# A recommendation tower (third-order feature crosses and a three-layer top) on one core: the set-up of the weights in front of tile 0 and the top layers of the last two tiles

**Profile.** One profiled execution on the slowest core, in us unless ns is written; L12 is line 12 of the kernel. 1 busy time (PEld: TensorE's weight loads), 2 busy tenths in 40 slices (PEclk: granted clock), 3 DMA queues, 4 the chain that ended last, 5 costly groups with the idle time before them and its releaser, 6 DMA issues.

```text
span 478.5 us, 11222 instructions
## 1 busy us (share of the span) xinstructions
PE 441.9 (92%) x4338; PEld 411.9 (86%) x4338; DVE 329.4 (69%) x482; ACT 311.5 (65%) x800; POOL 325.8 (68%) x330
## 2 busy tenths in 40 slices
PE   5566589899999999999999999999999999999986
PEld 2223488799999999999999999999999999999985
DVE  6197899687786959594959496958778595935000
ACT  5157679685757576766666675858575766666632
POOL 5777887777777777777777777777777777760000
PEclk9977799899999999999999999999999999999999
DMA  8831002121212112121202020202111121110000
GB/s 201 227 78 20 10 12 48 14 56 15 53 15 44 25 19 47 17 49 13 54 12 54 12 54 12 54 14 51 14 38 27 20 46 17 16 14 8 1 8 0
DMA packets 25158, 17.83 MB, mean 37 GB/s; under 512 B 11481, under 2 KB 22576, under 8 KB 25136
## 3 DMA queue, kind: packets, MB, share of 16 engines
q1 hardware_dynamic: 12480, 11.97, 9.1%
q0 software_dynamic: 10432, 5.36, 8.6%
q10 hardware_dynamic: 2224, 0.21, 0.4%
HBM read 15.71 MB, written 0.01 MB: 33 GB/s over the span
## 4 chain that ended last, share of the span: by engine, by line
PE 85%; ACT 7%; SPq 3%; DMA 2%; issue 2%; DVE 2%; ACTq 0%
PE bank L582 25%; PE bank L615 23%; PE bank L568 15%; PE bank L596 7%; PE bank L640 6%; PE bank L630 3%; PE bank L631 3%; ACT blockdiag_sb L792 2%; DMA top_activations_sb<-w_top_in 2%; ACT shared_sb L878 2%; PE bank L543 1%; SPq L440 1%; PE bank L648 1%; DVE blockdiag_sb L905 1%; SPq L442 1%
## 5 line engine op out<-in xcount | busy, mean ns | idle before, releaser
L519 POOL DMA_INDIRECT embedding_sb<-tbl,idx_all_sb x326 | 325.6, 999 | 102.9 <-issue 99.0
L615 PE MATMUL bank<-sums_sb,shared_sb 128*128 128x128 f32 x1024 | 118.1, 276 | 0.0
L615 PEld LDWEIGHTS bank<-sums_sb,shared_sb 128*128 128x128 f32 x1024 | 115.6, 192 | 2.6 <-issue 2.6
L911 DVE TENSOR_TENSOR one_hot_sb<-lookup_ids_sb,bank 125x2048 bf16<-125x2048 int32 (+1 forms) x30 | 115.1, 3878 | 0.0
L778 ACT ACTIVATE sums_sb<-bank 128x432 f32<-128x432 f32 x128 | 68.0, 531 | 51.2 <-PE bank L582 49.0
L582 PE MATMUL bank<-blockdiag_sb,products_sb 128*128 128x108 f32 x512 | 66.1, 283 | 0.0
L582 PE MATMUL bank<-blockdiag_sb,shared_sb 128*128 128x108 f32 x512 | 66.0, 283 | 0.0
L582 PEld LDWEIGHTS bank<-blockdiag_sb,products_sb 128*128 128x128 f32 x512 | 61.4, 196 | 0.0
L582 PEld LDWEIGHTS bank<-blockdiag_sb,shared_sb 128*128 128x128 f32 x512 | 61.2, 196 | 0.0
L568 PEld LDWEIGHTS bank<-blockdiag_sb,products_sb 128*80 128x80 f32 x512 | 41.3, 155 | 7.7 <-ACT blockdiag_sb L792 6.0
L568 PE MATMUL bank<-blockdiag_sb,products_sb 128*80 128x44 f32 x512 | 42.0, 246 | 5.9 <-ACT blockdiag_sb L792 5.9
(11 more groups left out here) (63 smaller groups left out, 484.0 us busy)
## 6 DMA issues: line engine op xcount, KB each, us to landing
lookup_ids_sb<-ids_lookup SPq DMA_DIRECT2D x15, 384.0 KB, 3.6
embedding_sb<-tbl,idx_all_sb POOLq DMA_INDIRECT x326, 2.4
sums_sb<-w2t SPq DMA_DIRECT2D x1, 1152.0 KB, 9.9
w_top_sb<-w_top_in SPq DMA_DIRECT2D x2, 512.0 KB, 6.5
sums_sb<-gram_sb SPq DMA_DIRECT2D x64, 16.0 KB
blockdiag_sb<-tbl SPq DMA_DIRECT2D x4, 156.2 KB
sums_sb<-gram_sb SPq DMA_DIRECT2D x32, 8.0 KB
sums_sb<-w2t SPq DMA_DIRECT2D x1, 384.0 KB, 6.2
```

The costliest lines, as they stand in the source:

```text
L519: pool.indirect_dma_start(out=E[u][:, f * K:(f + 1) * K], out_offset=None, in_=tables[f], in_offset=bass.IndirectOffsetOnAxis(ap=idx_all[: ...
L615: mm = pe.matmul(z, V[rows, s, :], T[rows, s, COLS[u]], start=n in (0, Z2_SLABS), stop=n in (Z2_SLABS - 1, NS - 1))
L911: dve.tensor_tensor(one_hot[:, c:c + m * n, :].rearrange("p (f c) b -> p f c b", f=m), ids_sb[u][0:LR, i:i + m, :].unsqueeze(2).broadcast_ ...
```

**Starting point.**

| what | value |
|---|---|
| median time (three executions) | 481.92 us |
| time of the profiled execution | 480.32 us |
| span of its profile | 478.5 us |
| TensorE matmul busy | 441.9 us (92%) |
| VectorE busy | 329.4 us (69%) |
| ScalarE busy | 311.5 us (65%) |
| GpSimd busy | 325.8 us (68%) |
| mean granted TensorE clock | 0.975 of full speed |

**Reference program.**

```python
e = jnp.stack([tbl_f[ids[:, f]] for f in range(26)], axis=1)      # 2048 x 26 x 32
def cin_layer(x_prev, x0, W, b):
    return jnp.einsum('bik,bjk,hij->bhk', x_prev, x0, W) + b[None, :, None]
x1 = cin_layer(e, e, W1, b1)                                      # W1: 128 x 26 x 26
x2 = cin_layer(x1, e, W2, b2)                                     # W2: 128 x 128 x 26
z = jnp.sum(jnp.concatenate([x1, x2], axis=1), axis=-1)           # 2048 x 256
h = jnp.concatenate([z, dense_ctx], axis=1)                       # 2048 x 272
h = jnp.maximum(h @ W_top1 + b_top1, 0.0)                         # 512 wide
h = jnp.maximum(h @ W_top2 + b_top2, 0.0)                         # 256 wide
y = h @ W_top3                                                    # 2048 x 1
```

**Change tried.** In the set-up, VectorE no longer adds the three terms. The own term goes into the PSUM banks of the weights as matmuls of the packed W1 with W2 itself (own_terms, part of turned_terms). The two permuted terms are copied, not added: one into the slabs SP (role 0, by ScalarE for fields 10 and up, by VectorE for the rest) and one into the slabs SM (role 1, by VectorE), and TensorE turns and adds both by matmuls with the identity, accumulating in PSUM (turned_terms). V1 has 260 or 288 columns per j where it had 453, and is made in another order of j. The slabs' transposing and scaling stands in front of tile 0 where it stood behind it, and VectorE scales two of the eight groups of four slabs. ScalarE rounds the parts of the dense inputs and tables behind the V1 copies where it did so between them. The constants are loaded ahead of the lookup tables. The block-diagonal of odd tiles is zeroed by VectorE where ScalarE did it.

At the end, the top1 products of tile 14 stand between the octets of tile 15 where they stood behind them, top3 is two matmuls with W_top3 where VectorE weighted and added h2 and a matmul with ones followed, and its result has a bank of its own. In z_sums the slabs of XYC come behind the ten slabs of the first fields.

```diff
...
-        W2_PARTS = ((0, 2), (2, 8), (8, F))
+        W2_PARTS = ((X, X + 2), (X + 2, Y), (Y, F), (C, X))
+        V1_ORDER = [j for part in W2_PARTS for j in range(*part)]
...
-        SLABS = [*range(S_1 + 1 + X, NS), *range(S_XYC, S_G), *range(S_1 + 1, S_1 + 1 + X), S_1, S_XY, S_G]
+        SLABS = [*range(S_1 + 1 + X, NS), *range(S_1 + 1, S_1 + 1 + X), *range(S_XYC, S_G), S_1, S_XY, S_G]
         Z2_SLABS = NS - 3
         QUADS = -(-NS // 4)
-        W_BANKS = (*T_BANK, HALF_BANK[0], TOP_BANK[0])
+        W_BANKS = (2, 3, 4, 5, 0, 1)
+        V_AHEAD = range(len(W_BANKS))
+        V_DVE = (4, 5)
+        V_ACT = [i for i in range(QUADS) if i not in V_DVE]
...
+        def term_runs(copy, role, slabs, runs):
+            for c, l, m, dims in runs:
+                a, r, steps = ((l, m, [(n, sl, sm) for n, sl, sm in dims]), (m, l, [(n, sm, sl) for n, sl, sm in dims]))[role]
+                j0 = 2 * SPARED if c - LO1 >= SPARE else 0
+                ks = tuple(d[0] for d in dims)
+                to = strided(slabs, j0 * slabs.ap[1][0] + c - LO1,
+                             [*([math.prod(ks[i + 1:]), k] for i, k in enumerate(ks)), [slabs.ap[1][0], F - j0]])
+                term = strided(V1, v1_row(a, r) + j0,
+                               [*([sa * v1_step(a) + sr * F, n] for n, sa, sr in steps), [1, F - j0]])
+                ins = copy(to, term)
             return ins
...
+        def term_xy(copy, role, slabs, j0, j1, x0, x1, at):
+            to = strided(slabs, at, [[slabs.ap[1][0], j1 - j0], [F - Y, x1 - x0], [1, F - Y]])
+            if role == 0:
+                term = strided(V1, v1_rest(x0, Y) + j0, [[1, j1 - j0], [V1_XY, x1 - x0], [X, F - Y]])
+            else:
+                term = strided(V1, v1_rest(Y, x0) + j0, [[1, j1 - j0], [X, x1 - x0], [V1_XY, F - Y]])
+            return copy(to, term)
+        def term_xys(copy, role, xyc, js):
+            for h in range(2):
+                term_xy(copy, role, xyc, h * XH, (h + 1) * XH, X, Y, h * XYR)
+            for h in range(2):
+                ins = term_xy(copy, role, js[:, h * SPARED:(h + 1) * SPARED], 2 * XH, X, X + 4 * h, X + 4 * h + 4, SPARE)
             return ins
...
-        V1_DVE = range(1, 9, 2)
-        V1_ACT = [j for j in range(F) if j not in V1_DVE]
...
+        V1_DVE = range(1, F - X, 2)
+        V1_ACT = [i for i in range(F) if i not in V1_DVE]
+        def v1_copy(copy, i):
+            j = V1_ORDER[i]
+            at, n = (v1_row(j, C), V1_C) if j < X else (v1_row(j, X if j < Y else Y), V1_XY)
+            return copy(V1[:, at:at + n], bank[:, i % V1_BANKS, 0:n])
...
+            for dst, src in ((scale_sb[:], scale), (ident_sb[:], ident), (b_sb[:, 0:1], b1), (b_sb[:, 1:2], b2)):
+                sp.dma_start(dst, src).then_inc(s_cload, 16)
...
-            for dst, src in ((scale_sb[:], scale), (ident_sb[:], ident), (b_sb[:, 0:1], b1), (b_sb[:, 1:2], b2)):
-                sp.dma_start(dst, src).then_inc(s_cload, 16)
...
-            for j in range(F):
+            for i, j in enumerate(V1_ORDER):
                 for n, (lo, _) in enumerate(W2_PARTS):
                     if j == lo:
                         pe.wait_ge(s_w2load[n], 16)
-                if j >= V1_BANKS:
-                    v1_copied(pe, j - V1_BANKS)
-                pe.matmul(bank[:, j % V1_BANKS, 0:V1W], w2_sb[:, j, :], w1s[:], start=True, stop=True).then_inc(s_v1, 1)
-            v1_complete(pe)
-            def weight_transposes():
-                pe.wait_ge(s_add, 4)
-                pe.wait_ge(s_cload, 16 * 4)
-                for k in range(2):
-                    pe.wait_ge(s_e0[k], OCT // 2 + FREE)
-                    pe.wait_ge(s_e1[k], OCT + FREE)
-                for i in range(QUADS):
-                    if i >= len(W_BANKS):
-                        pe.wait_ge(s_v, 4 * (i - len(W_BANKS) + 1))
-                    for n, s in enumerate(SLABS[4 * i:4 * i + 4]):
-                        mm = pe.transpose(bank[:, W_BANKS[i % len(W_BANKS)], n * H:(n + 1) * H], SP[:, s, :], ident_sb[:])
-                    mm.then_inc(s_vt, 1)
+                if i >= V1_BANKS:
+                    v1_copied(pe, i - V1_BANKS)
+                to = bank[:, i % V1_BANKS]
+                if j < X:
+                    mm = pe.matmul(to[:, 0:V1_C], w2_sb[:, j, :], w1s[:, C:X], start=True, stop=True)
+                else:
+                    mine, rest = (slice(X, Y), slice(Y, F)) if j < Y else (slice(Y, F), slice(X, Y))
+                    pe.matmul(to[:, 0:OWN_XY], w2_sb[:, j, :], w1s[:, mine], start=True, stop=True)
+                    mm = pe.matmul(to[:, OWN_XY:V1_XY], w2_sb[:, j, :], w1s[:, rest, C:X], start=True, stop=True)
+                mm.then_inc(s_v1, 1)
+            def quad(i):
+                return [(s, bank[:, W_BANKS[i % len(W_BANKS)], n * H:(n + 1) * H])
+                        for n, s in enumerate(SLABS[4 * i:4 * i + 4])]
+            def own_terms(i):
+                v1_copied(pe, F - len(W_BANKS) + i)
+                j = SLABS[4 * i] - S_1 - 1
+                spare = j < 2 * SPARED
+                pe.matmul(bank[:, W_BANKS[i], 0:4 * H], own[:, 0, :] if spare else SP[:, S_1, :], w2_sb[:, j:j + 4, :],
+                          start=True, stop=False)
+                if spare:
+                    pe.matmul(bank[:, W_BANKS[i], 0:4 * H], own[:, 1 + j // SPARED, :], w2_sb[:, 2 * XH:X, :],
+                              start=False, stop=False)
+            def turned_terms(i):
+                ahead = i in V_AHEAD
+                for n, (s, to) in enumerate(quad(i)):
+                    if not ahead and s > S_1:
+                        pe.matmul(to, SP[:, S_1, :], w2_sb[:, s - S_1 - 1, :], start=True, stop=False)
+                    elif S_XYC <= s < S_G:
+                        pe.matmul(to, own[:, 3, :], w2_sb[:, s - S_XYC, :], start=True, stop=False)
+                        pe.matmul(to, own[:, 4, :], w2_sb[:, s - S_XYC + XH, :], start=False, stop=False)
+                    both = s > S_1 or S_XYC <= s < S_G
+                    mm = pe.matmul(to, SP[:, s, :], ident_sb[:], start=not both, stop=not (ahead or both))
+                    if both:
+                        second = SM[:, s - S_1 - 1, :] if s > S_1 else SM_XY[:, s - S_XYC, :]
+                        mm = pe.matmul(to, second, ident_sb[:], start=False, stop=not ahead or n == 3)
+                mm.then_inc(s_vt, 1)
...
                     pe.wait_ge(s_e1[k], OCT * (t + 1) + FREE)
                 for n, s in enumerate(SLABS):
-                    if s == S_XYC:
+                    if s == S_1 + 1:
                         for r in range(2):
                             pe.wait_ge(s_e0[r], OCT // 2 * (t + 1) + FREE)
-                    if first and n % 4 == 0:
-                        pe.wait_ge(s_v, min(n + 4, NS))
                     if s == S_XY:
                         pe.wait_ge(s_gab, 16 * GRAM_MOVES * (t + 1))
...
+            def top1(e, done, cols, dense, chunks, single=False):
                 width = cols.stop - cols.start
                 if chunks[0] == 0:
-                    pe.wait_ge(s_yc, e + FREE)
+                    if single:
+                        pe.wait_ge(s_h2c, M2 * e)
+                    else:
+                        pe.wait_ge(s_yc, e + FREE)
                     pe.wait_ge(s_zc, 2 * done + FREE)
...
-            def top3(e, cols):
+            def top3(e, cols, to=bank[0:1, TOP_BANK[0]]):
                 pe.wait_ge(s_fold, M2 * (e + 1))
-                pe.matmul(bank[0:1, TOP_BANK[0], 0:cols.stop - cols.start], ones_sb[:], h2_sb[:, 0, cols],
+                pe.matmul(to[:, 0:cols.stop - cols.start], ones_sb[:], h2_sb[:, 0, cols],
                           start=True, stop=True).then_inc(s_y, 1)
+            def top3_direct(e, cols):
+                pe.wait_ge(s_h2c, M2 * (e + 1))
+                pe.wait_ge(s_yc, e + FREE)
+                for k in range(M2):
+                    mm = pe.matmul(y_bank[:, 0:cols.stop - cols.start], wt3_sb[:, k:k + 1], h2_sb[:, k, cols],
+                                   start=(k == 0), stop=(k == M2 - 1))
+                mm.then_inc(s_y, 1)
...
             def last_tile():
                 g, t, e = BLOCKS - 1, TILES - 1, BLOCKS - 1
-                before = (e, TILES - 1, COLS[0], slice(P * (TILES - 2), P * (TILES - 1)))
+                earlier = (e, TILES - 1, COLS[0], slice(P * (TILES - 2), P * (TILES - 1)))
                 octet(g, 1, t, 0)
                 top2(g - 1, BOTH, (0, 1))
                 octet(g, 1, t, 1)
+                top1(*earlier, (0, 1), single=True)
                 octet(g, 1, t, 2)
-                top3(g - 1, BOTH)
+                top1(*earlier, (2, 3), single=True)
+                top3(g - 1, BOTH, y_bank)
                 octet(g, 1, t, 3)
-                top1(*before, range(M1))
                 top2(e, COLS[0], range(M2))
                 z_sums(t, 1)
-                top3(e, COLS[0])
```

(200 more changed lines are left out.)

99 lines of the change are left out of this document (37 added, 62 removed).

**Estimate beforehand.** The prediction took TensorE to bound the kernel from tile 1 on; 481.9 us less 10.5 for tile 1's earlier start and 2.9 at the end gave 468.5 us, range 464 to 475.

**Effect.** The kernel now needs 2.8% less time.

The kernel after the change takes 467.85 us, median of four executions (467.3 to 471.25), against 482.36 us (481.32 to 486.3). The ratio is 0.972, with a 95% interval of 0.9682 to 0.9758: faster. The profiled execution took 467.3 us over a span of 465.5 us, before 480.32 us over 478.5 us.

The account below looks back on a forecast made before the run.

Parts of the forecast that it names:

- all tiles after tile 1 to move with it as a block: Between tile 1's start and tile 15's octets: everything is untouched and shifts together with tile 1, 10.5 us earlier.
- A start of tile 1 that was set 3 us too late: End of the set-up and tile 0: tile 1 starts at 75 to 76 us instead of 86.19, a gain of 10.5 us.
- V1's products: Set-up on TensorE: narrowed to 260 or 288 columns, about 16 us busy, ending near 24 us instead of 45.6.
- The own terms and the turned terms: Set-up on TensorE after V1: added products of 7 and 16 us, so the weights are ready near 47 us.
- The rival of a half clock there (491 us): Added set-up products take 46 us instead of 23, tile 1 some 12 us later; slower by over 1% given 0.04.
- Tile 0 was forecast at 50 us: After the set-up: tile 0's octets start near 50 us against 54.66, after the last operand group and ScalarE's scaling.
- the operands of tile 1 would be ready at about the same time as TensorE: Before tile 1: VectorE makes its operands meanwhile, ready about when TensorE ends tile 0's z_sums, near 74 us.
- The end: After tile 15's octets: moved top1 gives 2.4 us and the replaced weighting 0.5 us, together 2.9 us.
- the top1 of tile 14 between the octets: Tile 15: moved top1 costs about 1.35 us between octets, top2 starts at once, 2.4 us of 3.74 gained.
- The last output: Kernel's end: VectorE's two weighting steps, 0.7 us, give way to one more small matmul, gaining 0.5 us.

**Why the prediction was right, and where it missed.**

The prediction was 468.5 us, with a range of 464 to 475; the kernel takes 467.85 us against 482.36. The total was right, and so were most terms. The step that missed is the one that took all tiles after tile 1 to move with it as a block. A start of tile 1 that was set 3 us too late covered it. Tile 2 can't start before its embeddings are gathered, at 96.95 us, whatever tile 1 does. Tile 1's own work takes TensorE 21.6 us (72.28 to 93.89 us), so a tile 1 at the forecast 75.5 us would have been done at 97.1 us, just when tile 2 was ready; this is worked out from the rows and was not run. That the total came out so close is in part luck: with six gathers taken out of the stream the same kernel took 462.3 us, below the range.

The main cause of the gain: the time from the kernel's start to tile 1, 86.2 us before, is 72.3 us after, since the weights are transposed and scaled while TensorE and ScalarE had been waiting for inputs, and no longer between tile 0 and tile 1. Of the 13.9 us:

- 7.2 us lie in front of tile 0, which starts at 47.49 us instead of 54.66. TensorE's set-up products end at 43.8 us where the V1 products ended at 45.6, though they now hold the weights' own and turned terms as well: TensorE has no gap from 5.8 to 43.8 us, where it waited 14.0 us for ScalarE before. That is 1.8 us. The other 5.4 us are ScalarE's: behind the last V1 copy it zeroed a block-diagonal for 3.08 us and filled another for 5.5 us, with the lookup beside it; now it ends at 47.2 us with 2.0 us of filling left behind the last scaling. So it is ScalarE that sets tile 0's start after the change, and not the weights on TensorE.
- 7.0 us lie between the end of tile 0's octets and tile 1 (16.8 us before, 69.34 to 86.19, and 9.8 after, 62.47 to 72.28). The transposes with their waits, 7.3 us, and a wait of 2.24 us for ScalarE, which scaled for 8.4 us and then filled tile 1's block-diagonal for 5.6 us, are gone from there. The lookup, 2.4 us, has come there from in front of tile 0.
- Tile 0's octets took 0.3 us more.

Point by point:

- V1's products were forecast at 16 us busy and to end near 24 us. They took 21.3 us of overlapping busy time and ended at 21.5 us: the waits went altogether. In time of the engine the estimate was close, 21.5 - 5.8 = 15.7 us.
- The own terms and the turned terms were forecast at 7 and 16 us. They took 21.41 to 28.27 us, 6.9 us, and 28.27 to 43.84 us, 15.6 us, at full clock. The rival of a half clock there (491 us) did not come: TensorE had worked without a gap since 5.8 us. The low clock came behind the 3.64 us wait in front of tile 0 instead, and made tile 0's octets take 15.0 us, where tile 1's took 11.9 at full clock.
- Tile 0 was forecast at 50 us and came at 47.5; tile 1 at 75 to 76 and came at 72.3. The gain there is 13.9 us and not 10.5. That the operands of tile 1 would be ready at about the same time as TensorE held: ScalarE filled the last of them at 72.0 us, and z_sums ended at 72.2.
- That everything behind tile 1 is untouched and moves as a block failed. Tile 2 waited 3.07 us, since GpSimd's gathers, one every 1.25 us from 4 us on, had not brought its fields; then the clock was at half for some 4 us. So 10.6 us reached tile 15. With six of tile 0's 26 gathers replaced by plain loads, wait and low clock were gone, and the kernel took 462.3 us. Before the change the gathers were later still (the 62nd started at 95.3 us, after the change at 84.8), but TensorE came later too: the last operands of tile 2 were filled at 107.6 us and its octets could start only at 109.4.
- The end was forecast at 2.9 us. It gave 2.4 us: with the end alone put back the kernel took 470.2 us. The term that was mis-sized is the top1 of tile 14 between the octets: it was put at 1.35 us and costs two stretches of 1.08 us, 2.2 in all. From the last octet to the end of top2 4.0 us are saved (1.8 instead of 5.8 us), so that part gives 1.8 us and not 2.4. The last output gives the 0.5 us that were forecast for it.

What carries the 13.9 us was told apart only in part. In the kernel before, moving only the rounding behind the V1 copies ended V1 18 us sooner, but the lookup then waited 17.3 us, tile 1 started where it had, and the kernel took 485.5 us beside 480.8, a ratio of 1.0038 (0.9984 to 1.0092): no gain. Leaving out half of VectorE's adds there changed nothing either: 481.4 us against 481.4. Leaving out three quarters of the scaling as well gave 6.8 us. So before the change VectorE's adds did not bind; behind tile 0 ScalarE's scaling and filling did, with TensorE's transposes and z_sums some 2 us under them. Whether the scaling cut without the adds gives the same was not tried. In the new order VectorE does bind: with the first copies and the adds of the terms on VectorE the kernel took 470.8 us, 3.0 us more, of which slower gathers are a part. These runs fit the reading that taking VectorE's adds away is worth something only once the transposes and the scaling stand in front of tile 0, but none puts that order alone to the test. How much the order, the narrower V1, the zeroing on VectorE and the share of copies on ScalarE bring by themselves was not tried; the split of the 13.9 us above is read from the two traces.

**What to carry to other kernels.**

Work that is done once belongs where the bounding engine still waits for inputs, and the other engines' shares of it have to be looked at with it: the rounding moved alone, or the adds cut alone, gave nothing. When a start-up phase shrinks, look at the stream that was never on the path because it had until then. Here it is the gathers: their rate (1.25 us each), the count of 62 and the 10 us of work behind the last one could be read beforehand and give the earliest start of tile 2. A wait in front of matmuls is to be counted with the half clock behind it: here 3.07 us cost 1.7 us more, and 3.64 us some 3 us more.

**What the runs showed of the hardware.**

An indirect gather that takes 0.94 us by itself took up to 7.46 us in the kernel before, and 8.29 us in the run with the rounding moved, while VectorE ran f32 adds of two SBUF operands. Beyond 0.94 us each, the first 62 gathers took 14.9 us before the change, 11.3 of them in three gathers beside these adds, and 4.7 us after it. So taking adds off VectorE also speeds what GpSimd feeds.

The half clock can come behind a wait or during it. After 3.07 us without matmuls the granted clock was 1.00 for the first 1.05 us of work and then 0.57 on average over 4 us. In front of tile 0 after the change TensorE waited 3.64 us; the clock fell in the last 0.2 us of it and was 0.50 for the first 6.5 us of work. With the adds on VectorE the wait there was 6.42 us: the clock was 1.00 for its first 4.3 us, 0.50 for the other 2.1, and stayed there for over 10 us of work. A wait of 1.20 us in that run left it at 1.00.
